# An attention and experts layer on one core: the loads of x go behind the stacks' transfers, and the gate's columns and k's exchange are made earlier

## The chip, the cores and the metric

One core of one Trainium2 chip. The time is the device time of one execution in microseconds (us). Engines: PE is TensorE, DVE VectorE, ACT ScalarE, POOL GpSimd, SP SyncE, which only issues transfers here. "SPq" and "ACTq" in rows are the instructions with which SP and ACT issue DMA transfers.

## What is computed

x has 16 batches of 256 tokens of 256 numbers. Attention has 16 heads of 16, with rotary embedding on q and k; then a residual and a layer norm; then 16 experts, of which each token takes the best two, a residual and a layer norm.

```python
q, k, v = heads(x @ q_w.T + q_b), heads(x @ k_w.T + k_b), heads(x @ v_w.T + v_b)
probs = softmax(einsum('bhqd,bhkd->bhqk', rope(q), rope(k)) * scaling)
x = layernorm(x + einsum('bhqk,bhkd->bhqd', probs, v) @ out_w.T + out_b)
p = sigmoid(x @ gate_w.T); w, idx = top_k(p / p.sum(-1), 2)
gate, up = split(einsum('th,ehf->etf', x, gate_up_proj))
y = einsum('eti,eih->eth', silu(gate) * up, down_proj)
x = layernorm(x + einsum('eth,te->th', y, combine(w, idx)))
```

## The kernel before

Each engine has its own program, and semaphores tie them. The attention stage is a software pipeline over iterations i = 0 to 21; a step with lag L works in iteration i on batch i - L. PE's order is written out by hand: each iteration has eight steps of two halves, and each half computes one head of `scores` (lag 3, L1022), one head of `max_scores` (lag 2, L1034), which finds the maximum of each row of scores, and then one unit of the table UNITS: `vv0` and `vv1` (v of batch i - 3, L1054) in step 0, `qk0` (q of batch i, L1049) in step 2, `qk1` (k) in step 4, `pv`, `tr`, `at`, `op`, `ps` in between. `pv2` is the last, behind head 15.

**From q and k to stacks.** PE fills q (j = 0) or k (j = 1). VectorE multiplies by the cosine (`turn_cos`, L746). ScalarE exchanges the halves (`exchange`, L546). `turn` multiplies these by the sine and adds (on POOL L434 and L438, for k of batches 0 and 1 on VectorE, L713 and L717). ScalarE rounds the result to bf16 (`high_plane`, L554), and `split` makes the two lower planes (POOL L444, L446, L448; for k of batches 0 and 1 VectorE, L722 to L726). `stack_plane` (L304 to L313) then copies the planes into `stacks`, three buffers, with 24 transfers for a batch, 12 for q and 12 for k. SP issues them in iteration i for batch i - 1; for batches 0 and 1 ScalarE issues six of them (`BY_ACT`). `max_scores(b, 0)` on PE waits for all 24 of its batch.

**SP's program** (L337 to L364) in iteration i: wait for `vv1` of batch i - 3, which PE makes in the same iteration; load xT of batch i + 1 (L341); wait until the scores of batch i - 4 are done; 12 transfers of q's stacks; wait until the residual has read xn; load xn of batch i - 3 (L350); 12 transfers of k's stacks; then a part of the experts' weights in iterations 0 and 4 to 7 (L357), or padding rows in 5 to 12 (L364). All leave in this order.

**The gate's columns.** The logits of the experts come with the matmuls of the output projection: `wv` and `wo` have 16 more columns each, made once. In order: PE computes the mean of the gate's weights (L1113, behind iteration 1's work), VectorE writes `wv`'s columns (L837), PE multiplies them by the output weights (`wog`, L1120) and computes the bias that v brings (L1124), VectorE writes `wo`'s columns and `bo_sb` (L841, L844), PE computes the gate's bias (`bog`, L1136 and L1139, in step 1 of iteration 2) and VectorE copies it (L859). `keep_warm` (L1101) runs matmuls whose result is not used. In VectorE's program L837 stands behind `turn(1, 1)`, which waits for ScalarE's `exchange(1, 1)`; ScalarE has `exchange(i, 0)` at head 5, `high_plane(i, 0)` at head 9 and `exchange(i, 1)` at head 10 of its own order.

Behind the pipeline follow the drain (iterations 16 to 21), the table of the experts' blocks, the experts over 79 blocks of 128 rows, and the sum of the answers with the second layer norm.

Of the kernel before, what the change touches and what calls it, by code (L numbers as in the profile page):

```python
# [86 lines left out]
def build(nc, x, xT, wqkT, wvT, woT, wo_rows, gateT, bqk, bv, bo, bo_rows, gup, down, const, pads, out):  # L87
# [8 lines left out]
    with ExitStack() as ctx:  # L96
# [225 lines left out]
        def _(sp):  # L322
# [14 lines left out]
            for i in range(ITERATIONS):  # L337
                if i >= 1 and runs(i + 1, 0):
                    if i >= 3:
                        sp.wait_ge(filled["vv1"], i - 2)  # L340
                    sp.dma_start(xT_b[:, (i + 1) % 4], xT_c[:, :, (i + 1) * S:(i + 2) * S]).then_inc(s_xT[(i + 1) % 4], 16)  # L341
                if runs(i, 1):
                    if i >= 4:
                        sp.wait_ge(s_score, H * (i - 3))
                    for l in range(3):
                        stack_plane(sp, i - 1, 0, l)
                if runs(i, 3):
                    if i >= 4:
                        sp.wait_ge(s_xb, i - 3)
                    sp.dma_start(xn[:], x_t[:, (i - 3) * ST:(i - 2) * ST, :]).then_inc(s_xn, 16)  # L350
                if runs(i, 1):
                    for l in range(1 if i - 1 in BY_ACT else 0, 3):
                        stack_plane(sp, i - 1, 1, l)
                for n, at in enumerate(WGU_AT):
# [168 lines left out]
        def _(act):  # L523
# [79 lines left out]
            for i in range(ITERATIONS):  # L603
                for head in range(H):
# [32 lines left out]
                    elif head == 5:  # L637
                        if runs(i, 0):
                            exchange(i, 0)
                    elif head == 8:  # L640
                        if runs(i, 4):
# [4 lines left out]
                    elif head == 10:  # L646
                        if runs(i, 2):
                            maxima_high(i - 2, 0)
                        if runs(i, 0):
                            exchange(i, 1)  # L650
                    elif head == 11:
                        if runs(i, 5):
                            first_expert(i - 5)
                    elif head == 12:
                        if runs(i, 2):
                            maxima_rows(i - 2, 0)
# [44 lines left out]
        def _(dve):  # L701
# [124 lines left out]
            dve.wait_ge(s_rot, 16)  # L826
            for i in range(ITERATIONS):
                if i - 1 in BY_DVE:
                    split(i - 1, 1)
                if i in BY_DVE:  # L830
                    turn_cos(i, 0)
                    turn_cos(i, 1)
                    turn(i, 1)
                if i == 1:
                    dve.wait_ge(s_mean, 1)
                    for k in range(KC):
                        V_.tensor_tensor(wv[:, k, D:D + E], ps_score[:, 0, 2, 0:E], gw[:, k, :],  # L837
                                         ALU.subtract).then_inc(s_gate, 1)
                if i == 2:
                    dve.wait_ge(s_wog, 1)  # L840
                    V_.tensor_copy(wo[:, :, D:D + E], ps_score[:, 0, 0, 0:KC * E].rearrange("p (c e) -> p c e", c=KC)  # L841
                                   ).then_inc(s_gate, 1)
                    dve.wait_ge(s_bias, 1)
                    V_.tensor_tensor(bo_sb[:], ps_score[:, 0, 2, :], bo_sb[:], ALU.add).then_inc(s_bo, 1)  # L844
                    setup()
                for head in range(H):
# [5 lines left out]
                    elif head == 4:  # L852
                        if runs(i, 5):
                            order_of_chances(i - 5)
                        if runs(i, 0) and i not in BY_DVE:
                            turn_cos(i, 0)
                        if i == 2:
                            dve.wait_ge(s_bog, 1)
                            V_.tensor_copy(bo_gate[:], ps_score[:, 0, 0, KC * E:KC * E + E]).then_inc(s_gate, 1)  # L859
                    elif head == 5:  # L860
# [150 lines left out]
        def _(pe):  # L1011
# [95 lines left out]
            for i in range(ITERATIONS):  # L1107
                if i == 2:
# [7 lines left out]
                    pe.wait_ge(s_gate, 2)  # L1116
                    pe.wait_ge(s_swap[1], 2)
                    for h in range(KC):
                        for k in range(KC):
                            mm = T.matmul(ps_score[:, 0, 0, h * E:(h + 1) * E], wo_turned[:, k, h * P:(h + 1) * P],  # L1120
                                          wv[:, k, D:D + E], start=(k == 0), stop=(k == KC - 1))
# [3 lines left out]
                    mm.then_inc(s_bias, 1)  # L1125
                    keep_warm(WARM_UP // 2)
                if i == 3:
# [4 lines left out]
                for step in range(8):  # L1132
                    if (i, step) == (2, 1):
                        pe.wait_ge(s_gate, 3)
                        for k in range(KC):
                            T.matmul(ps_score[:, 0, 0, KC * E:KC * E + E], bo_cols[:, k], wv[:, k, D:D + E],  # L1136
                                     start=(k == 0), stop=False)
                        for k in range(KC):
                            mm = T.matmul(ps_score[:, 0, 0, KC * E:KC * E + E], bv_cols[:, k], wo[:, k, D:D + E],  # L1139
                                          start=False, stop=(k == KC - 1))  # L1140
                        mm.then_inc(s_bog, 1)
                    for half in range(2):
# [166 lines left out]
```

## Time and profile before

| | us |
|---|---|
| runs | 619.0, 622.39, 621.99; median 621.99 |
| the profiled execution, its own time | 620.43 |
| its span, first to last instruction | 618.6 |
| PE busy | 535.2 (87%) |
| DVE busy | 394.8 (64%) |
| ACT busy | 341.6 (55%) |
| POOL busy | 380.8 (62%) |

The mean granted clock of TensorE is 0.939 of full speed. Matmuls are pipelined and their ends are modelled, so a busy PE is not PE at its peak; the idle time before an instruction, with what ended it, tells more. The page's chain of work is followed back from the last instruction, at each step to what released it.

### The profile page before, as it was taken

What the parts mean: (1) busy time and instruction counts of PE and PEld (TensorE: products, weight loads), DVE (VectorE), ACT (ScalarE), POOL (GpSimd) and SP (SyncE); (2) the same over time, 40 slices, a digit from 0 to 9 for tenths busy, and PEclk for the clock granted to TensorE, in tenths of its full rate; (3) what the DMA queues carried; (4) which work ended last, traced back from release to release, by engine and by line L of the source; (5) the groups of instructions that cost most, each with busy time, mean ns of one, the idle gap of its engine ahead of it and who ended that gap; (6) DMA issues with size and microseconds to landing.
All of it is one profiled execution on the core that took longest, in us unless ns stands there. A gap on an engine that the chain in (4) does not pass through costs nothing.

```text
span 618.6 us, 13674 instructions
## 1 busy us (share of the span) xinstructions
PE 535.2 (87%) x3803; PEld 399.0 (64%) x3803; DVE 394.8 (64%) x1187; ACT 341.6 (55%) x865; POOL 380.8 (62%) x471
## 2 busy tenths in 40 slices
PE   8288798999999999999999988834799999999792
PEld 7165475676676676667667665523588888887582
DVE  2467475987877887787787985333255555555372
ACT  2214565686687677667668864820355555542053
POOL 7525464587888887787888840653165655656253
PEclk9687898999999999999999997966799999999897
DMA  8731333455654454454354442116355555553893
GB/s 294 194 81 49 90 104 99 115 167 144 178 145 119 135 145 117 128 158 118 100 149 131 109 138 104 54 52 188 103 163 164 163 164 164 164 164 104 317 370 137
DMA packets 97864, 89.42 MB, mean 145 GB/s; under 512 B 8608, under 2 KB 88224, under 8 KB 97408
## 3 DMA queue, kind: packets, MB, share of 16 engines
q1 hardware_dynamic: 88464, 67.62, 37.2%
q0 software_dynamic: 6864, 18.82, 10.2%
q10 hardware_dynamic: 2464, 2.11, 1.2%
q8 instruction: 34, 0.56, 0.4%
q14 instruction: 38, 0.31, 0.2%
HBM read 40.08 MB, written 27.10 MB: 109 GB/s over the span
## 4 chain that ended last, share of the span: by engine, by line
PE 43%; SPq 30%; DMA 9%; issue 7%; POOL 4%; DVE 3%; ACT 1%; ACTq 1%; POOLq 0%; DVEq 0%
SPq L312 27%; PE ps_score L1188 11%; PE ps_unit L1202 6%; PE ps_unit L1054 5%; DMA stacks<-planes 5%; PE ps_max L1034 3%; PE ps_score L1022 3%; PE ps_score L1180 3%; PE ps_score L1215 2%; POOL xs_dram L426 2%; DVE negmax L731 2%; DMA stacks<-mT 2%; PE ps_max L1196 1%; PE ps_unit L1049 1%; SPq L350 1%
## 5 line engine op out<-in xcount | busy, mean ns | idle before, releaser
L731 DVE TENSOR_REDUCE negmax<-ps_max 128x2 f32<-128x512 f32 x256 | 173.3, 685 | 49.9 <-PE ps_max L1034 49.7
L535 ACT ACTIVATE probs<-ps_score 128x512 f32<-128x512 f32 x256 | 148.4, 597 | 46.9 <-PE ps_score L1022 46.2
L509 POOL DMA_INDIRECT ys_dram<-planes,answer_i x79 | 75.7, 959 | 71.3 <-issue 47.5
L1034 PE MATMUL ps_max<-stacks 96*128 96x256 bf16 x512 | 100.4, 278 | 21.7 <-DMA stacks<-planes 17.1
L1022 PE MATMUL ps_score<-stacks 98*128 98x256 bf16 x512 | 100.2, 278 | 4.4 <-DMA stacks<-mT 4.4
L1188 PE MATMUL ps_score<-wgu,V 128*128 x316 | 82.7, 385 | 0.0
L1022 PEld LDWEIGHTS ps_score<-stacks 98*128 98x128 bf16 x512 | 44.7, 99 | 48.5 <-issue 21.4
L426 POOL DMA_INDIRECT xs_dram<-x,slot_i x64 | 63.8, 996 | 16.8 <-issue 15.5
L1034 PEld LDWEIGHTS ps_max<-stacks 96*128 96x128 bf16 x512 | 48.4, 99 | 36.7 <-DMA stacks<-planes 20.7
L1049 PE MATMUL ps_unit<-xT_b,wqk 128*128 128x256 f32 x240 | 56.9, 380 | 1.2 <-DMA bqk_sb<-in_bqk 1.0
L1188 PEld LDWEIGHTS ps_score<-wgu,V 128*128 128x128 f32 x316 | 54.9, 194 | 4.5
L951 DVE COPY V<-ps_max 128x128 f32<-128x128 f32 x79 | 23.1, 292 | 52.9 <-PE ps_max L1196 52.9
L434 POOL TENSOR_TENSOR rope_b<-rope_b,cst 128x512 f32<-128x512 f32 x30 | 38.3, 1277 | 26.9 <-ACT rope_b L546 26.7
L444 POOL TENSOR_TENSOR rope_b<-rope_a,planes 128x512 f32<-128x512 f32 x30 | 34.7, 1158 | 29.7 <-ACT planes L554 29.7
L670 ACT COPY V<-ps_score 128x256 f32<-128x256 f32 x79 | 29.4, 372 | 39.7 <-PE ps_score L1180 39.6
L1049 PEld LDWEIGHTS ps_unit<-xT_b,wqk 128*128 128x128 f32 x240 | 43.1, 190 | 6.9 <-DMA bqk_sb<-in_bqk 1.2
L1202 PE MATMUL ps_unit<-stacks,V 128*128 x158 | 47.3, 381 | 0.0
L676 ACT ACTIVATE V<-ps_score 128x128 f32<-128x128 f32 x79 | 21.9, 278 | 40.8 <-PE ps_score L1188 40.8
L746 DVE SCALAR_TENSOR_TENSOR rope_a<-ps_unit,bqk_sb,cst 128x256 f32<-128x256 f32 x60 | 26.3, 480 | 26.4 <-PE ps_unit L1049 19.6
L438 POOL TENSOR_TENSOR rope_a<-rope_a,rope_b 128x512 f32<-128x512 f32 x30 | 38.1, 1270 | 4.6 <-POOL rope_b L434 0.4
L1054 PE MATMUL ps_unit<-wv,xT_b 128*128 128x272 f32 x128 | 39.3, 434 | 0.0
L546 ACT ACTIVATE rope_b<-ps_unit,bqk_sb 128x256 f32<-128x256 f32 x60 | 24.9, 464 | 24.9 <-DVE rope_a L746 18.2
(178 smaller groups left out, 1004.9 us busy)
## 6 DMA issues: line engine op xcount, KB each, us to landing
stacks<-planes SPq DMA_DIRECT2D x372, 64.0 KB
probs<-xs_dram SPq DMA_DIRECT2D x79, 129.0 KB, 2.2
xT_b<-in_xT SPq DMA_DIRECT2D x16, 256.0 KB, 3.0
wgu<-in_gup SPq DMA_DIRECT2D x8, 512.0 KB, 5.3
xn<-in_x SPq DMA_DIRECT2D x16, 256.0 KB
stacks<-ys_dram SPq DMA_DIRECT2D x3, 1024.0 KB, 11.7
wgu<-ys_dram SPq DMA_DIRECT2D x3, 1024.0 KB, 13.3
out<-x SPq DMA_DIRECT2D x6, 512.0 KB, 4.1
```

The source lines that it names most:

```text
L312: engine.dma_start(stacks[at:QROWS:2 * PAIRS, b % 3, j], planes[:, b % 2, 2 * j + half, l, :]).then_inc(s_stack[b % 3], 16)
L426: pool.indirect_dma_start(out=xs_dram, out_offset=bass.IndirectOffsetOnAxis(ap=slot_i[:, ST * b + t, k:k + 1], axis=0), in_=x1[:, ST * b + ...
L434: pool.tensor_tensor(rope_b[:, two], rope_b[:, two], c("sin").rearrange("p (c t) -> p c t", c=2), ALU.mult).then_inc(s_rope[j], 1)
L509: pool.indirect_dma_start(out=ys_dram, out_offset=bass.IndirectOffsetOnAxis(ap=answer_i[:, u4:u4 + 1], axis=0), in_=yb[:, u4, :], in_offse ...
L535: nc.scalar.activation(probs[:, pair % 4, 2 * (head % 2):2 * (head % 2) + 2], score_bank(b, head).rearrange("p (k t) -> p k t", k=ST), ACT ...
L731: V_.tensor_reduce(negmax[:, :, h // 8, h % 8], ps_max[:, h % 2], X, ALU.max, negate=True).then_inc(s_red, 1)
L1022: mm = T.matmul(score_bank(b, head)[:, kt * S:(kt + 1) * S], stacks[0:SROWS, b % 3, 1, head, kt * P:(kt + 1) * P], stacks[0:SROWS, b % 3, ...
L1034: mm = T.matmul(ps_max[:, head % 2, qt, :], stacks[0:QROWS, b % 3, 0, head, qt * P:(qt + 1) * P], stacks[0:QROWS, b % 3, 1, head, :], star ...
L1049: mm = T.matmul(part(b, j)[:, (n % 2) * S:(n % 2) * S + S], wqk[:, k, n * P:(n + 1) * P], xT_b[:, b % 4, k, :], start=(k == 0), stop=(k == ...
L1054: mm = T.matmul(unit(name)[:, 0:D + E], xT_b[:, b % 4, k, t * P:(t + 1) * P], wv[:, k, :], start=(k == 0), stop=(k == KC - 1))
L1188: mm = T.matmul(ps_score[:, 1, 2 * u, :], xgT[:, u, n, :], wgu_flat[:, n, bass.ds(offset[b], 2 * I)], start=(n == 0), stop=(n == KC - 1))
L1202: T.matmul(ps_unit[:, u, 0:D], interT[:, u, :], wdn_flat[:, bass.ds(offset.pop(b), D)], start=True, stop=True).then_inc(s_y, 1)
```

## The change

In SP's program the load of xT, and the load of xn, are placed behind both halves of the stacks' transfers, each with its wait. ScalarE exchanges k's halves for batches 0 and 1 right after q's. VectorE writes `wv`'s gate columns ahead of k's split of batch 0, and `wo`'s columns and `bo_sb` ahead of `turn(1, 1)`. On PE the gate's bias is computed before iteration 2 rather than in its step 1, in a bank that no one else uses there; `wog` goes to `ps_max`, the wait for k's exchange of batch 0 goes, and the second warm-up is 8 in place of 4.

```diff
             for i in range(ITERATIONS):
-                if i >= 1 and runs(i + 1, 0):
-                    if i >= 3:
-                        sp.wait_ge(filled["vv1"], i - 2)
-                    sp.dma_start(xT_b[:, (i + 1) % 4], xT_c[:, :, (i + 1) * S:(i + 2) * S]).then_inc(s_xT[(i + 1) % 4], 16)
                 if runs(i, 1):
                     if i >= 4:
                         sp.wait_ge(s_score, H * (i - 3))
                     for l in range(3):
                         stack_plane(sp, i - 1, 0, l)
+                if runs(i, 1):
+                    for l in range(1 if i - 1 in BY_ACT else 0, 3):
+                        stack_plane(sp, i - 1, 1, l)
+                if i >= 1 and runs(i + 1, 0):
+                    if i >= 3:
+                        sp.wait_ge(filled["vv1"], i - 2)
+                    sp.dma_start(xT_b[:, (i + 1) % 4], xT_c[:, :, (i + 1) * S:(i + 2) * S]).then_inc(s_xT[(i + 1) % 4], 16)
                 if runs(i, 3):
                     if i >= 4:
                         sp.wait_ge(s_xb, i - 3)
                     sp.dma_start(xn[:], x_t[:, (i - 3) * ST:(i - 2) * ST, :]).then_inc(s_xn, 16)
-                if runs(i, 1):
-                    for l in range(1 if i - 1 in BY_ACT else 0, 3):
-                        stack_plane(sp, i - 1, 1, l)
...
                     elif head == 5:
                         if runs(i, 0):
                             exchange(i, 0)
+                        if i in BY_DVE:
+                            exchange(i, 1)
...
-                        if runs(i, 0):
+                        if runs(i, 0) and i not in BY_DVE:
                             exchange(i, 1)
...
             for i in range(ITERATIONS):
+                if i == 1:
+                    dve.wait_ge(s_mean, 1)
+                    for k in range(KC):
+                        V_.tensor_tensor(wv[:, k, D:D + E], ps_score[:, 0, 2, 0:E], gw[:, k, :],
+                                         ALU.subtract).then_inc(s_gate, 1)
                 if i - 1 in BY_DVE:
                     split(i - 1, 1)
                 if i in BY_DVE:
                     turn_cos(i, 0)
                     turn_cos(i, 1)
-                    turn(i, 1)
                 if i == 1:
-                    dve.wait_ge(s_mean, 1)
-                    for k in range(KC):
-                        V_.tensor_tensor(wv[:, k, D:D + E], ps_score[:, 0, 2, 0:E], gw[:, k, :],
-                                         ALU.subtract).then_inc(s_gate, 1)
-                if i == 2:
                     dve.wait_ge(s_wog, 1)
...
                     V_.tensor_tensor(bo_sb[:], ps_score[:, 0, 2, :], bo_sb[:], ALU.add).then_inc(s_bo, 1)
+                if i in BY_DVE:
+                    turn(i, 1)
+                if i == 2:
+                    dve.wait_ge(s_bog, 1)
+                    V_.tensor_copy(bo_gate[:], ps_score[:, 0, 3, KC * E:KC * E + E]).then_inc(s_gate, 1)
                     setup()
...
                     keep_warm(WARM_UP)
                     pe.wait_ge(s_gate, 2)
-                    pe.wait_ge(s_swap[1], 2)
...
                     mm.then_inc(s_bias, 1)
-                    keep_warm(WARM_UP // 2)
+                    pe.wait_ge(s_bo, 1)
+                    for k in range(KC):
+                        T.matmul(ps_score[:, 0, 3, KC * E:KC * E + E], bo_cols[:, k], wv[:, k, D:D + E],
+                                 start=(k == 0), stop=False)
+                    for k in range(KC):
+                        mm = T.matmul(ps_score[:, 0, 3, KC * E:KC * E + E], bv_cols[:, k], wo[:, k, D:D + E],
+                                      start=False, stop=(k == KC - 1))
+                    mm.then_inc(s_bog, 1)
+                    keep_warm(WARM_UP)
```

## Rows read from the trace of the kernel before

**Rows 1.** The page: the chain's shares by line, and xT's transfers.
```profile
SPq L312 27%; PE ps_score L1188 11%; PE ps_unit L1202 6%; PE ps_unit L1054 5%; DMA stacks<-planes 5%; PE ps_max L1034 3%; PE ps_score L1022 3%; PE ps_score L1180 3%; PE ps_score L1215 2%; POOL xs_dram L426 2%; DVE negmax L731 2%; DMA stacks<-mT 2%; PE ps_max L1196 1%; PE ps_unit L1049 1%; SPq L350 1%
...
xT_b<-in_xT SPq DMA_DIRECT2D x16, 256.0 KB, 3.0
```
**Rows 2.** The waits: who waited for whom, us, times, longest.
```profile
PE ps_max L1034 <- DMA stacks<-planes: 17.1, 12, 4.1
```
**Rows 3.** The waits of SP's queue.
```profile
SPq L341 <- PE ps_unit L1054: 65.5, 12, 16.9
```
**Rows 4.** Timeline of SP, 213 to 233: start, duration, instruction.
```profile
214.07 0.37 SPq L341 DMA_DIRECT2D xT_b<-in_xT  x1
214.55 8.35 SPq L312 DMA_DIRECT2D stacks<-planes  x12
...
223.91 7.95 SPq L312 DMA_DIRECT2D stacks<-planes  x12
```
**Rows 5.** The chain in order of time: start, duration, what.
```profile
96.11 4.22 DMA stacks<-planes
...
231.25 2.60 DMA stacks<-planes
```
**Rows 6.** Timeline of PE: in brackets idle before, and what ended it.
```profile
74.38 0.61 PE L1034 MATMUL ps_max<-stacks 96*128 96x256 bf16 x2 [4.14 <-DMA stacks<-planes]
...
100.38 0.61 PE L1034 MATMUL ps_max<-stacks 96*128 96x256 bf16 x2 [2.77 <-DMA stacks<-planes]
...
123.41 0.39 PE L1034 MATMUL ps_max<-stacks 96*128 96x256 bf16 x2 [0.56 <-DMA stacks<-planes]
...
208.80 0.38 PE L1022 MATMUL ps_score<-stacks 98*128 98x256 bf16 x2
...
211.37 0.39 PE L1034 MATMUL ps_max<-stacks 96*128 96x256 bf16 x2 [0.65 <-DMA stacks<-planes]
...
216.53 1.89 PE L1049 MATMUL ps_unit<-xT_b,wqk 128*128 128x256 f32 x8
...
233.90 0.39 PE L1034 MATMUL ps_max<-stacks 96*128 96x256 bf16 x2 [1.48 <-DMA stacks<-planes]
...
322.37 0.39 PE L1034 MATMUL ps_max<-stacks 96*128 96x256 bf16 x2 [0.94 <-DMA stacks<-planes]
```
**Rows 7.** Windows: length, busy of PE, PEld, DVE, ACT, POOL; PEclk; DMA.
```profile
21.00:25.00 4.00, 0.00 (x0) 0.00 (x0) 0.00 (x0) 0.84 (x2) 2.13 (x2) 0.55 0.61 150
73.00:77.00 4.00, 2.62 (x8) 1.80 (x9) 0.69 (x1) 0.17 (x1) 0.00 (x0) 0.50 0.09 23
...
167.90:189.70 21.80, 20.90 (x179) 14.79 (x180) 17.39 (x48) 15.85 (x38) 18.07 (x22) 1.00 0.58 167
```
**Rows 8.** Timeline of all engines, the start to iteration 3.
```profile
13.06 12.44 SPq L312 DMA_DIRECT2D stacks<-planes  x18
...
13.41 3.70 PE L1101 MATMUL ps_max<-cst 128*128 128x256 f32 x16
...
15.30 1.47 POOL L448 TENSOR_TENSOR planes<-rope_b,planes 128x512 bf16<-128x512 f32 x1
...
16.43 5.27 ACTq L312 DMA_DIRECT2D stacks<-planes  x6
...
29.06 1.89 PE L1120 MATMUL ps_score<-wv,attn 128*128 128x16 f32 x8 [11.95 <-DVE wv L837]
...
35.58 0.60 PE L1034 MATMUL ps_max<-stacks 96*128 96x256 bf16 x4
...
49.75 0.58 PE L1022 MATMUL ps_score<-stacks 98*128 98x256 bf16 x2 [0.32 <-DMA stacks<-mT]
```
**Rows 9.** Timeline of POOL, 211 to 236.
```profile
212.35 0.19 POOL L468 TENSOR_SCALAR vareps<-moments 128x2 f32<-128x2 f32 x1 [1.00 <-DVE moments L785]
...
214.31 1.16 POOL L444 TENSOR_TENSOR rope_b<-rope_a,planes 128x512 f32<-128x512 f32 x1 [0.41 <-ACT planes L554]
...
231.62 1.26 POOL L438 TENSOR_TENSOR rope_a<-rope_a,rope_b 128x512 f32<-128x512 f32 x1
```

More of the change, by code:

```diff
@@ L832, in _ @@
                     turn_cos(i, 1)
-                    turn(i, 1)
                 if i == 1:
-                    dve.wait_ge(s_mean, 1)
-                    for k in range(KC):
-                        V_.tensor_tensor(wv[:, k, D:D + E], ps_score[:, 0, 2, 0:E], gw[:, k, :],
-                                         ALU.subtract).then_inc(s_gate, 1)
-                if i == 2:
                     dve.wait_ge(s_wog, 1)
-                    V_.tensor_copy(wo[:, :, D:D + E], ps_score[:, 0, 0, 0:KC * E].rearrange("p (c e) -> p c e", c=KC)
+                    V_.tensor_copy(wo[:, :, D:D + E], ps_max[:, 0, 0, 0:KC * E].rearrange("p (c e) -> p c e", c=KC)
                                    ).then_inc(s_gate, 1)
@@ L856, in _ @@
                             turn_cos(i, 0)
-                        if i == 2:
-                            dve.wait_ge(s_bog, 1)
-                            V_.tensor_copy(bo_gate[:], ps_score[:, 0, 0, KC * E:KC * E + E]).then_inc(s_gate, 1)
                     elif head == 5:
@@ L1116, in _ @@
                     pe.wait_ge(s_gate, 2)
-                    pe.wait_ge(s_swap[1], 2)
                     for h in range(KC):
                         for k in range(KC):
-                            mm = T.matmul(ps_score[:, 0, 0, h * E:(h + 1) * E], wo_turned[:, k, h * P:(h + 1) * P],
+                            mm = T.matmul(ps_max[:, 0, 0, h * E:(h + 1) * E], wo_turned[:, k, h * P:(h + 1) * P],
                                           wv[:, k, D:D + E], start=(k == 0), stop=(k == KC - 1))
@@ L1132, in _ @@
                 for step in range(8):
[L1133 to L1141, printed above, removed]
                     for half in range(2):
```

## The prediction

> **What bounds the kernel now.** I read the page first, then the waits, then the timelines of SyncE (SP) and TensorE (PE). The chain that ended last puts 27% of the span on SP's issue of the stacks' transfers (L312), more than on any line of PE [rows 1]. So in the attention stage two engines take turns. The waits say where they meet: PE stood 12 times, 17.1 us in all, before the first `max_scores` of an iteration because stacks had not landed [rows 2], and SP stood 12 times, 65.5 us, on `vv1` of the same iteration ahead of its load of xT (L341) [rows 3].
>
> One turn of the loop [rows 4]: xT is issued at 214.07, twelve stack transfers from 214.55, xn after them, twelve more from 223.91 to 231.86. The last lands 2.60 us after its issue [rows 5], and PE, idle for 1.48 us, starts the next iteration at 233.90 [rows 6]. Only then can `vv1` be made, which lets SP issue xT again. The ring is: stacks land, PE reaches `vv1`, xT, 24 stacks, land. SP, once through, is idle until `vv1` is made, and its transfers are never early. That PE is busy for 20.90 us of a period of 21.80 [rows 7] must not mislead: it does not set the period, though without the stalls it would.
>
> PE's own work per iteration: from 123.41 to 322.37 lie nine iterations, 198.96 us [rows 6]. The 12 stalls are 17.1 us, of which the first three are 4.14, 2.77 and 0.56 [rows 2, 6]; so nine are 9.6, and (198.96 - 9.6) / 9 = 21.0 us of work.
>
> **Part 1: SP's order.** Nothing is added or taken away; each iteration's xT and xn go behind the 24 stacks. SP then waits, before the stacks of i-1, only for the scores of i-4, that is for head 15 of PE's iteration i-1: its matmuls ended at 209.18 [rows 6], where the stacks went out at 214.55. From their start to 231.86 the 24 took 17.3 us with xn's 1.0 between [rows 4]; alone 16.3, and 2.6 to land, 18.9. They then land at 228.1 instead of 233.85. PE would want them at 211.37 (less a stall of 0.65, so about 210.7) + 21.0 = 231.7. The slack is 3.6 us, so in the steady state all of the stall goes, and even the slowest landing shown, 4.22 us [rows 5], fits. SP's turn is 16.3 + 0.5 (xT) + 0.9 (xn) and under 1 for pads or weights, some 18.5 us of 21.0, so SP itself isn't the next bound.
>
> What is behind: xT for the next iteration is now issued about 225.8 instead of 214.07, lands 3.0 us later [rows 1], 228.8, and is first read by `qk0`, 5.2 us into PE's iteration (216.53 against 211.37 [rows 6]), so at 231.7 + 5.2 = 236.9: 8.1 us to spare. xn is needed later still, by POOL, and its own wait, on the reading of the batch before, is over by then. Both cost nothing by that cover. The planes for the second twelve are ready: POOL's split of k begins at 214.31 [rows 9], and its last piece ended 3.1 us later, while the second twelve now begin at 209.2 + 8.35 = 217.6, and those of its last piece 6 us on.
>
> What is next late? POOL: from 212.35 to the end of the row at 231.62, 20.5 us, with 0.4 of idle [rows 9], 20.1 of work against 21.0. VectorE has 17.39 busy in a period of 21.8 [rows 7]. Nothing else reaches 21.0, but POOL has only 0.9 left.
>
> Steady sum: nine stalls, 9.6 us.
>
> **Part 2: the gate's columns and k's exchange.** Now PE stands idle from 17.1 to 29.06, at first with nothing due, then on `wv` by VectorE [rows 8]. VectorE makes it behind `turn(1, 1)`, which waits for ScalarE's exchange, which stands behind six DMA issues (16.43 to 21.70) and `high_plane(1, 0)` [rows 8]. So `wog` runs at 29.06, bias next, a short warm-up, and the first `max_scores` at 35.58. The change cuts this chain at both ends. The gate needs only the mean, which PE makes right ahead of its warm-up at 13.41 [rows 8]; by then VectorE is through turn(0, 1), whose exchange no longer stands behind `high_plane(0, 0)`. So `wv` stands about 14, and VectorE's split and turn_cos are over by 18. PE's warm-up ends at 17.1, `wog` at full clock takes half of the 1.89 shown after the clock had fallen [rows 7, 8], bias as much again, to 19.1; `bo_sb` at 19.6; `bog` to 20.8, warm-up of 3.7 [rows 8] to 24.5. VectorE's new waits (`s_wog`, `s_bias`) have turn(1, 1) queued behind them; ScalarE's exchange for it still stands behind six DMA issues of 5.27 us [rows 8] and isn't there before 20.9 either, so they cost nothing, at most 1 us, and k's stacks of batch 1 are wanted only in iteration 3. If this timetable is too quick by up to 3.8 us, PE's wait for the stacks, below, covers it.
>
> Then PE waits for the stacks of batch 0. SP issues their 18 from 13.06 to 25.50 [rows 8], which this change moves by nothing, and the last lands 2.6 to 4.2 later [rows 5]: 28.1 to 29.7. I take 28.3, as 2.60 is the commoner kind. The start of `max_scores` gains 7.3 us.
>
> Against this stands the clock. After PE's idle from 17.1, the stretch 21 to 25 has a mean granted clock of 0.55: it fell to 1.2 GHz about 4.3 us into the idle. In the idle of 4.14 before 74.38 it fell as well: the stretch 73 to 77 is wholly at 0.50 [rows 6, 7]. Here PE would idle 3.8 us (24.5 to 28.3), so I expect iteration 2 to begin at 1.2 GHz, where the kernel before ran it at 2.4. It is bound by VectorE's reductions apart from `qk0`, whose eight matmuls I put at 1.8 at full clock and twice that at half: 1.8 more. (16 matmuls of that size took 3.70 at full clock [rows 8].) So iteration 3 starts at 49.75 [rows 8] - 7.3 + 1.8 = 44.25, a gain of 5.5; from 3 (both of `qk` slow, late landing) to 7.5 (clock kept).
>
> A further doubt is POOL's add L438, on the path to SP's first stack; VectorE's turn(0, 1) now runs beside it. Where POOL ran beside VectorE's turn, L448 took 1.47 [rows 8] and L444, of the same shape and alone, 1.16 [rows 9]. So I reckon 0.3 for the doubt, inside the range. The Trainium skill, SBUF: State Buffer, "Who interferes with whom", says that a VectorE instruction with two inputs in SBUF and a GpSimd one that reads SBUF lock each other out for the whole instruction. By that rule the loser would stand about 1 us (L438 takes 1.26 [rows 9]) and the forecast be 0.7 later than by the row; the row shows a stretch of 0.3 and no standstill, so the trace doesn't bear the rule out in full.
>
> **Part 3: iterations 3 to 5.** SP reaches the stacks of batch 2 at about 39 (26 + 12.4 for batch 1 + xT), since it no longer waits for `vv1` of iteration 3, which began at 49.75 [rows 8]; they land about 58 and iteration 4 wants them at 44.25 + 20.5 = 64.7. The stalls of 4.14, 2.77 and 0.56 go: 7.5 us. With them goes the slow clock that they bring: iterations 4 and 5 worked 100.38 - 2.77 - 74.38 = 23.2 and 123.41 - 0.56 - 100.38 = 22.5 us [rows 6] where 21.0 is the work at full clock, so 2.2 + 1.5 = 3.7 us.
>
> **The sum.** 9.6 + 5.5 + 7.5 + 3.7 = 26.3 us. The profiled execution took 620.4 around a span of 618.6, so 594.1. The median of the runs, 622.0, lies 1.6 above it: 595.7. The drain, the experts and the output follow PE's last iterations and keep their length.
>
> **Rivals.** (a) Only the steady part comes: the stacks of batch 0 land late or iteration 2 runs at half clock throughout, and the start's 5.5 shrinks to nothing: 595.7 + 5.5 = 601. For it: PE idles again just there. Against: SP's issues end at 25.50 all the same. (b) A second wait takes the stall's place. POOL has 0.9 us per iteration; if its work or VectorE's chain to it stretches by 1.5, PE's period is 21.6 and 12 x 0.6 = 7 come back: 603. For: POOL waits 1.00 for VectorE's moments [rows 9], a sign of tight coupling. Against: iteration work was 21.0 after stalls of 0.56 and of 1.48 alike. (c) It doesn't do what it says: SP's wait for the scores, or the planes, hold the stacks where they were, and only the start's gain is had: 622.0 - 5.5 = 616.5. Against: both stand ready in the trace of before. (d) Slower: xT, now behind 24 transfers, comes too late for `qk0`, and PE stands there each time. It decides beyond the 8.1 us of slack; to lose 26 us and more over 13 iterations it would have to land about 10 us late, 13 after issue, where 3.0 is the median [rows 1]: 625.
>
> **Chances.** Forecast 0.70, (a) 0.13, (b) 0.10, (c) 0.03, (d) 0.02; 0.02 for the rest. The forecast's own bounds are 590 (the start gains 7.5, and a collision in the drain may go as well) to 599. To hold 8 in 10 the range takes in (a) and most of (b): 589 to 605. A measurement of this kernel can tell about 0.5%, 3 us, from no change. Faster by more: 0.95; within: 0.02; slower: 0.03.
>
> **What would show it.** In the profile after: no wait of PE for stacks<-planes from iteration 4 on; SP's stacks starting straight after PE's scores of head 15, and its L341 behind them, with no long wait; iterations of 21.0 us; the first `max_scores` near 28 and the first scores near 44, with a granted clock of 0.5 around 29; clock near 1.0 from 70 to 105. PE waits for POOL or VectorE between iterations would mean (b), a wait of `qk0` on xT (d). The number is wrong most likely by the start, if the clock stays up or the stacks come late.

## The result, and the profile after

The changed kernel takes 595.43 us (median of 4, 593.32 to 596.27) against 621.75 of the kernel before (median of 4): ratio 0.957, interval 0.952 to 0.962. That is 26.3 us faster; forecast was a time of 595.7. The profiled executions differ by 25.2 us (620.43 and 595.19), and their spans likewise (618.6 and 593.4). Runs more than 1.5% above the fastest run of their kernel count as slow and are left out of every median and ratio in this document.

The page of the changed kernel: engines (busy, share of the span, instructions), the granted clock in 40 slices, the chain by engine and by line, and the group of `max_scores`.
```profile
PE 532.4 (90%) x3811; PEld 398.6 (67%) x3811; DVE 406.4 (68%) x1187; ACT 341.0 (57%) x865; POOL 380.9 (64%) x471
...
PEclk9967999999999999999999989757999999999897
...
PE 62%; DVE 10%; DMA 8%; issue 7%; SPq 6%; POOL 4%; ACT 2%; ACTq 0%; POOLq 0%; DVEq 0%
PE ps_score L1189 12%; PE ps_unit L1052 8%; PE ps_score L1025 6%; PE ps_max L1037 6%; PE ps_unit L1203 6%; PE ps_unit L1057 5%; DVE negmax L733 4%; SPq L312 4%; DMA stacks<-mT 4%; PE ps_score L1181 3%; PE ps_score L1073 3%; PE ps_unit L1073 3%; DVE rope_a L748 2%; PE ps_score L1216 2%; PE ps_score L1090 2%
...
L1037 PE MATMUL ps_max<-stacks 96*128 96x256 bf16 x512 | 100.6, 279 | 9.4 <-DMA stacks<-planes 4.9
```
SP's issue of the stacks has all but left the chain: 4% where it was 27% [rows 1]. PE carries it now. Line numbers moved by two or three: `max_scores` is L1037, `scores` L1025, q's and k's fills L1052, `vv` L1057, xT L349, xn L353.

The waits of the changed kernel, PE's and then SP's.
```profile
PE ps_max L1037 <- DMA stacks<-planes: 4.9, 2, 4.7
...
PE ps_score L1025 <- DMA stacks<-mT: 3.9, 5, 2.0
```
```profile
SPq L312 <- PE ps_score L1025: 38.7, 13, 4.5
...
SPq L353 <- POOL xb L459: 25.9, 2, 19.1
```
Twelve waits of PE for stacks are two: 4.7 us before the very first `max_scores` and 0.2 in the drain [rows 2]. SP's long wait on `vv1` [rows 3] is gone; it now waits for the scores, which are done earlier. In place of the stalls stands a smaller wait that was not forecast, for the maxima's rows (`stacks<-mT`).

SP's timeline after, one turn: it answers to [rows 4].
```profile
214.63 16.32 SPq L312 DMA_DIRECT2D stacks<-planes  x24
230.99 0.47 SPq L349 DMA_DIRECT2D xT_b<-in_xT  x1
231.50 0.78 SPq L353 DMA_DIRECT2D xn<-in_x  x1
232.32 0.61 SPq L364 DMA_DIRECT2D xs_dram<-in_pads  x1
235.57 16.01 SPq L312 DMA_DIRECT2D stacks<-planes  x24
```
The period is 20.94 us, the 24 take 16.3 as reckoned, and SP idles 2.6 us before the second of these turns (1.8 before the first).

Where the time went, by the start of `vv0` in PE's iterations. The rows of PE's timeline for iterations 3 and 16, before and then after:
```profile
50.56 2.02 PE L1054 MATMUL ps_unit<-wv,xT_b 128*128 128x272 f32 x4
...
343.46 1.08 PE L1054 MATMUL ps_unit<-wv,xT_b 128*128 128x272 f32 x4
```
```profile
49.16 2.02 PE L1057 MATMUL ps_unit<-wv,xT_b 128*128 128x272 f32 x4
...
320.93 1.08 PE L1057 MATMUL ps_unit<-wv,xT_b 128*128 128x272 f32 x4
```

| iteration | before | after | gained so far | forecast |
|---|---|---|---|---|
| 3 | 50.56 | 49.16 | 1.4 | 5.5 |
| 6 | 123.64 | 110.47 | 13.2 | 16.7 |
| 16 | 343.46 | 320.93 | 22.5 | 26.3 |
| end | 618.6 | 593.4 | 25.2 | 26.3 |

So iterations 3 to 15 gave 21.1 us (7.5 + 3.7 + 9.6 = 20.8 forecast), the start 1.4 (5.5), and the drain 2.7 (none). The last two misses, 4.1 us too little and 2.7 too much, partly cancel.

The start of the changed kernel, in order of time; it answers to [rows 8].
```profile
5.62 3.77 PE L1052 MATMUL ps_unit<-xT_b,wqk 128*128 128x256 f32 x8 [0.98 <-DMA bqk_sb<-in_bqk]
...
12.88 1.27 POOL L438 TENSOR_TENSOR rope_a<-rope_a,rope_b 128x512 f32<-128x512 f32 x1
12.94 1.76 DVE L715 TENSOR_TENSOR rope_b<-rope_b,cst 128x512 f32<-128x512 f32 x1 [0.91 <-ACT rope_b L546]
14.83 12.87 SPq L312 DMA_DIRECT2D stacks<-planes  x18
...
22.34 3.70 PE L1104 MATMUL ps_max<-cst 128*128 128x256 f32 x16
...
30.77 1.03 PE L1037 MATMUL ps_max<-stacks 96*128 96x256 bf16 x4 [4.73 <-DMA stacks<-planes]
...
33.96 3.18 PE L1052 MATMUL ps_unit<-xT_b,wqk 128*128 128x256 f32 x8
...
40.27 3.43 PE L1052 MATMUL ps_unit<-xT_b,wqk 128*128 128x256 f32 x8
...
48.35 0.58 PE L1025 MATMUL ps_score<-stacks 98*128 98x256 bf16 x2 [0.30 <-DMA stacks<-mT]
```
Two things are to be seen. The first fill of q takes 3.77 us, where it took 1.99 in the profile of before, and puts all that follows 1.8 us later, SP's first stack at 14.83 with it. The profiles of both orders below show this fill now long and now short, so it is no effect of the change. And both fills of iteration 2 take over 3.1 us, where the forecast had only q's at half clock. The windows (PEclk is the third number from the end):
```profile
29.00:33.00 4.00, 1.87 (x8) 0.69 (x8) 2.38 (x6) 0.00 (x0) 0.95 (x3) 0.59 0.67 184
33.00:37.00 4.00, 3.81 (x13) 2.70 (x12) 1.79 (x3) 0.00 (x0) 0.00 (x0) 0.56 0.54 133
37.00:41.00 4.00, 2.46 (x13) 1.45 (x12) 3.79 (x8) 0.84 (x2) 1.86 (x2) 0.87 0.38 96
41.00:45.00 4.00, 3.36 (x13) 2.32 (x12) 1.75 (x4) 1.33 (x3) 3.10 (x4) 0.70 0.43 124
```
The granted clock falls to 1.2 GHz, comes back, and falls again within iteration 2.

### The profile page after: what moved, and what is told of

The parts are those of the page before. It is cut to its first block, busy times and chain, and to the rows that moved or that the text cites. A ratio compares the mean times of both kernels' runs of the same rounds, so it can differ in the third digit from the quotient of the medians.

```text
span 593.4 us, 13689 instructions
## 1 busy us (share of the span) xinstructions
PE 532.4 (90%) x3811; PEld 398.6 (67%) x3811; DVE 406.4 (68%) x1187; ACT 341.0 (57%) x865; POOL 380.9 (64%) x471
## 4 chain that ended last, share of the span: by engine, by line
PE 62%; DVE 10%; DMA 8%; issue 7%; SPq 6%; POOL 4%; ACT 2%; ACTq 0%; POOLq 0%; DVEq 0%
PE ps_score L1189 12%; PE ps_unit L1052 8%; PE ps_score L1025 6%; PE ps_max L1037 6%; PE ps_unit L1203 6%; PE ps_unit L1057 5%; DVE negmax L733 4%; SPq L312 4%; DMA stacks<-mT 4%; PE ps_score L1181 3%; PE ps_score L1073 3%; PE ps_unit L1073 3%; DVE rope_a L748 2%; PE ps_score L1216 2%; PE ps_score L1090 2%
## 5 line engine op out<-in xcount | busy, mean ns | idle before, releaser
L1037 PE MATMUL ps_max<-stacks 96*128 96x256 bf16 x512 | 100.6, 279 | 9.4 <-DMA stacks<-planes 4.9
L1025 PE MATMUL ps_score<-stacks 98*128 98x256 bf16 x512 | 99.2, 276 | 3.9 <-DMA stacks<-mT 3.9
L1025 PEld LDWEIGHTS ps_score<-stacks 98*128 98x128 bf16 x512 | 44.2, 98 | 47.3 <-issue 18.6
L426 POOL DMA_INDIRECT xs_dram<-x,slot_i x64 | 63.8, 996 | 16.9 <-issue 15.1
L1037 PEld LDWEIGHTS ps_max<-stacks 96*128 96x128 bf16 x512 | 48.8, 99 | 22.8 <-DVE negmax L733 9.6
L1052 PE MATMUL ps_unit<-xT_b,wqk 128*128 128x256 f32 x240 | 61.5, 402 | 1.2 <-DMA bqk_sb<-in_bqk 1.0
L434 POOL TENSOR_TENSOR rope_b<-rope_b,cst 128x512 f32<-128x512 f32 x30 | 38.3, 1278 | 21.9 <-ACT rope_b L546 21.6
L1052 PEld LDWEIGHTS ps_unit<-xT_b,wqk 128*128 128x128 f32 x240 | 46.3, 203 | 8.2 <-DMA bqk_sb<-in_bqk 1.2
L678 ACT ACTIVATE V<-ps_score 128x128 f32<-128x128 f32 x79 | 21.9, 278 | 40.5 <-PE ps_score L1189 40.5
L438 POOL TENSOR_TENSOR rope_a<-rope_a,rope_b 128x512 f32<-128x512 f32 x30 | 38.3, 1277 | 4.6 <-POOL rope_b L434 0.4
L1181 PE MATMUL ps_score<-cst,probs 128*128 128x128 f32 x158 | 30.9, 278 | 8.7 <-DMA probs<-xs_dram 8.5
```

The lines of the kernel that those rows point to most:

```text
L426: pool.indirect_dma_start(out=xs_dram, out_offset=bass.IndirectOffsetOnAxis(ap=slot_i[:, ST * b + t, k:k + 1], axis=0), in_=x1[:, ST * b + ...
L434: pool.tensor_tensor(rope_b[:, two], rope_b[:, two], c("sin").rearrange("p (c t) -> p c t", c=2), ALU.mult).then_inc(s_rope[j], 1)
L438: pool.tensor_tensor(rope_a[:, two], rope_a[:, two], rope_b[:, two], ALU.add).then_inc(s_rope[j], 1)
L1025: mm = T.matmul(score_bank(b, head)[:, kt * S:(kt + 1) * S], stacks[0:SROWS, b % 3, 1, head, kt * P:(kt + 1) * P], stacks[0:SROWS, b % 3, ...
L1037: mm = T.matmul(ps_max[:, head % 2, qt, :], stacks[0:QROWS, b % 3, 0, head, qt * P:(qt + 1) * P], stacks[0:QROWS, b % 3, 1, head, :], star ...
L1052: mm = T.matmul(part(b, j)[:, (n % 2) * S:(n % 2) * S + S], wqk[:, k, n * P:(n + 1) * P], xT_b[:, b % 4, k, :], start=(k == 0), stop=(k == ...
```

## The experiments

They ran in three groups, each on a chip of its own (numbers 8, 9 and 4; which one the result above comes from is not known), and each with runs of the kernel before. The kernel before is quicker there: medians 613.5, 616.4 and 614.5, single runs from 610.4 to 619.8. The changed kernel ran only in the second group and takes 594.9, ratio 0.966 (0.961 to 0.971), a gain of 21 to 22 us. The first group holds the experiments up to **xn between**, the second those from **the changed kernel again** to **all together**, the third the rest. Times are compared within a group; the times expected in the first group were reckoned from the 621.75 and 595.4 of the result, so there the gains and the traces decide.

**SP's order alone.** The kernel before with only the change in SP's program, the first hunk of the diff.

> The kernel before with SP's new order alone (xT and xn behind the 24 stack transfers); gate's columns and k's exchange as before. Theory: SP's wait for vv1 ahead of xT made all stalls of the loop, and the start was worth only the 1.4 us by which iteration 3 began earlier in the profile of the changed kernel (48.35 against 49.75). Then this kernel takes 595.4 + 1.4 = 597, within 1. Rival: the start is worth the 5.5 us of the prediction and something else in the changed kernel hid it: 601. Under both, PE has no wait for stacks from iteration 4 on.

Measured: 590.4 and 595.3 us, 592.8 in the middle (two more, 601.1 and 601.5, are left out), ratio 0.966 (0.959 to 0.973). In the profile `vv0` of iteration 3 is at 52.63, of 4 at 72.48, of 16 at 323.36, and from iteration 4 on no wait for stacks is left. Iterations 3 to 15 took 270.7 us; before, 292.9. The order alone brings the loop's gain. Two runs on another chip can't choose between the two theories. The profile only shows that this kernel has no gain at the start: its first fill is a long one, 3.78, and less these 1.8 us iteration 3 begins where it did before. What the start is worth is read from the other kernels below.

**The start alone.** The changed kernel with the first hunk of the diff undone.

> The changed kernel with SP's old order (xT first, xn between the halves); gate's columns and k's exchange early. Theory: 621.75 - 1.4 = 620.3, with the stalls of 4.1, 2.8 and then about 1 us before max_scores back, 17 us in sum. Rival: 621.75 - 5.5 = 616.3. The first max_scores should come near 30, PE idle about 4 us before it, and both q's and k's fills of iteration 2 take over 3 us in place of 1.9.

Measured: 613.4 us (3 runs, 608.0 to 613.5) against 613.5, ratio 0.997 (0.990 to 1.003). The profiled execution took 620.2 us at a mean clock of 0.936, where the other three had 0.947 to 0.955. The waits of PE in this kernel, 40 to 365:
```profile
PE ps_max L1037 <- DMA stacks<-planes: 18.5, 12, 4.4
```
All twelve stalls of the loop are back. The first fill was short here, and `vv0` of iteration 3 came at 47.10: on equal terms the start is worth 50.56 - 47.10 = 3.5 us, neither the 1.4 of the pair of profiles above nor the 5.5 of the forecast. In this execution it doesn't reach the end: the lead of 3.5 is 2.9 at iteration 5, 2.4 at iteration 9 and nothing from iteration 11 on, worn away in stalls that sum to 18.5 in place of 17.1 [rows 2]. The time can't be told from that of the kernel before. The interval takes in a gain of 6 us as well as a loss of 2, so neither of the expected gains, 1.4 and 5.5, is excluded, and that the start's lead is lost in the stalls is shown for the profiled execution alone.

**A fifth buffer.** The kernel before, SP's order kept, but xT's load no longer waits for the same iteration. Tables of the later stage share storage with tensors of the attention stage.
```diff
-        xT_b = sb("xT_b", [P, 4, KC, S])
+        xT_b = sb("xT_b", [P, 5, KC, S])
...
-                    if i >= 3:
-                        sp.wait_ge(filled["vv1"], i - 2)
-                    sp.dma_start(xT_b[:, (i + 1) % 4], ...)
+                    if i >= 4:
+                        sp.wait_ge(filled["vv1"], i - 3)
+                    sp.dma_start(xT_b[:, (i + 1) % 5], ...)
```

> The kernel before, its order of SP kept (xT ahead of the stacks, xn between), but xT_b with a fifth buffer, so that the load of batch i + 1 waits for vv1 of the iteration before (over long since). Small tables share storage with tensors of the attention stage to make room. Theory: the wait bounded the loop, not the place of the 256 KB transfer: as SP's order alone, 597, at most 1 more for xn between the halves. Rival: the xT and xn transfers ahead of the stacks delay their landing, and moving them is what brought the gain: above 605, with PE's waits for stacks left in part.

Measured: 598.7 us (593.4 to 601.2), ratio 0.974 (0.968 to 0.981), beside 0.966 (0.959 to 0.973) for the new order. Iterations 3 to 15 took 270.2 us, with the new order 270.7. The medians lie 6 us apart, the intervals overlap, and in the profiles the difference is behind the loop: iteration 17 took 21.4 us here and 18.0 there. PE's waits for stacks from 40 on:
```profile
PE ps_max L1033 <- DMA stacks<-planes: 0.6, 1, 0.6
```
That one is in the drain. This tells the two readings of the 27% apart: SP's queue wasn't too slow, it was let go too late. With xT's 256 KB still ahead of the stacks, and only its wait shortened, the stalls are gone.

**xn between.** The changed kernel with xn's load back between q's and k's stacks.

```diff
                     for l in range(3):
                         stack_plane(sp, i - 1, 0, l)
+                if runs(i, 3):
+                    ...
+                    sp.dma_start(xn[:], ...)
                 if runs(i, 1):
                     for l in range(1 if i - 1 in BY_ACT else 0, 3):
                         stack_plane(sp, i - 1, 1, l)
```

> The changed kernel, but xn again between q's and k's stacks. Theory: the stacks land 3.6 us ahead of need and xn takes 0.9 of it, so nothing in the loop; in iterations 15 and 16 SP waits there for the residual, up to 1 us. 595.4 to 596.4. Rival: xn's wait or its 256 KB was part of the bound: each iteration longer by about 0.5, 601.

Measured: 593.6 us (586.9 to 594.7), ratio 0.965 (0.958 to 0.972). The changed kernel has no run in the first group to set beside it, but no wait of PE for a transfer is left between iterations 4 and 15: xn's place cost nothing where it was. Iterations 5 to 7, 20.9 us each here, were 21.3, 21.9 and 21.3 in the changed kernel: a hint that moving xn had a price, taken up below.

**The changed kernel again**, with no edit, as a reference.

> The changed kernel itself, as the reference for the three beside it: 595.4 as before, within 2. Profiles so far differ at the very start: with a first fill of q of 3.8 us (at half clock) in place of 2.0 everything is 1.85 us later, in kernels of either kind. If that is chance, this profile may show either.

Measured: 594.9 us (6 runs, 593.6 to 598.4). This time the first fill is short (1.99) and `vv0` of iteration 3 at 47.18: again 3.4 us before 50.56. The slow fill comes and goes with the same code. Iterations 6 and 7 took 21.8 and 22.6 us. The trace of this kernel at 122 to 130:
```profile
122.85 0.45 SPq L349 DMA_DIRECT2D xT_b<-in_xT  x1
123.35 0.48 SPq L353 DMA_DIRECT2D xn<-in_x  x1
123.87 0.50 SPq L357 DMA_DIRECT2D wgu<-in_gup  x1
124.28 0.62 ACTq L562 DMA_DIRECT2D stacks<-mT  x1
...
129.60 0.39 PE L1025 MATMUL ps_score<-stacks 98*128 98x256 bf16 x2 [0.82 <-DMA stacks<-mT]
```
1 MB goes out within 1.5 us (256, 256 and 512 KB), and ScalarE's 8 KB of maxima's rows leave in the midst of it, 0.4 us behind the 512 KB. The next iteration's scores wait for them until 129.60, 5.3 us after their issue; in a quiet moment, at 46.22, the chain of the changed kernel shows 2.00 for the same transfer. In iteration 7 the 512 KB lead by 1.0 us, and PE waits 1.7. With xn between, the same two leave the other way round, and there is no wait:
```profile
124.48 0.62 ACTq L562 DMA_DIRECT2D stacks<-mT  x1
124.67 0.47 SPq L357 DMA_DIRECT2D wgu<-in_gup  x1
```

**A longer warm-up.** The changed kernel, with this edit ahead of iteration 2:
```diff
-                    keep_warm(WARM_UP)
+                    keep_warm(2 * WARM_UP)
```

> The changed kernel with the second warm-up twice as long (16 in place of 8), which fills the 4.5 us in which PE stands before the first max_scores. Theory: the start gave 3.3 and not 5.5 us because the granted clock was at half for both fills of iteration 2 (3.2 and 3.4 us in place of 1.9); with PE kept busy it stays up, and iteration 2, from the first max_scores to the first scores, takes 14.2 instead of 17.6 to 17.9: 3.5 us faster than the changed kernel, 592. Rival: iteration 2 is bound by VectorE's reductions and its longer chain, the clock hardly counts: no change.

Measured: 594.0 us against 594.9, 0.9 and within the spread. PE's idle before the first `max_scores` is down to 0.87 us, yet in the profile the clock fell all the same, just after 33, and the fills took 3.50 and 3.17. The idle as the only cause falls here: the clock drops without it. That it has a part isn't excluded. In the five profiles with 3.0 us or more of idle both fills are slow each time; in the six with the long warm-up, which leaves 0.5 to 2.1 us, both are slow in three, q's alone in two and neither in one.

**The experts' second weights later.** The changed kernel with the 2 MB load of `wdn` in iteration 18.
```diff
-                if i == B + 1:
+                if i == B + 2:
```

> The changed kernel with the 2 MB load of the experts' second weights issued one iteration later (18 in place of 17). Theory: in the drain this load runs into ScalarE's 8 KB transfer of the maxima's rows, for which PE then waits 2.0 us (4.1 in the kernel before); apart from it the wait is gone, and the time is 2 us shorter: 593.4. Rival: the drain is set by POOL's and VectorE's chain behind PE, and the wait is hidden: no change.

Measured: 588.9 us against 594.9: 6.0 us, three times what I expected. Between the profiles of after_again and wdn_later 5.0 of it lie in iteration 17. The drain of the changed kernel shows why: first its timeline, then its windows.
```profile
343.32 1.48 SPq L368 DMA_DIRECT2D stacks<-in_down  x1
344.38 0.62 ACTq L562 DMA_DIRECT2D stacks<-mT  x1
...
349.77 0.39 PE L1025 MATMUL ps_score<-stacks 98*128 98x256 bf16 x2 [2.02 <-DMA stacks<-mT]
```
```profile
350.00:355.00 5.00, 5.00 (x39) 3.08 (x37) 3.65 (x11) 3.32 (x7) 0.43 (x2) 0.66 0.76 274
```
The wait is 2.0, but the 5 us after it run at a mean clock of 0.66; with the load moved the same stretch is at 1.00. From `vv0` of iteration 17 to that of 18 PE took 20.4 us in the changed kernel, 22.3 in its second profile, where the wait was 2.4, and 17.3 with the load moved. The kernel before paid more still: 4.1 us of wait, 23.8 in all. The drain's 2.7 us of gain are this collision, milder in that execution; the second profile would have gained 0.5.

**All together.** The edits of xn_between, long_warm and wdn_later on the changed kernel.

> The changed kernel with xn between q's and k's stacks, the long warm-up and the late load of the experts' second weights. Theory: 3.5 + 2, and up to 1.8 of waits for the maxima's rows in iterations 5 to 7, which the profile with xn between did not show: 588 to 590. Rival: each hidden by another wait: 594 to 595.

Measured: 585.1 us (583.5 to 585.9), ratio 0.949 (0.945 to 0.954). That is 9.9 us under the changed kernel on the same chip, and 3 us under the lower bound of what I expected. Its profile has the full clock through iteration 2, which the long warm-up alone didn't show.

**Combined again**, with three variants of it on the same chip.

> The combined kernel once more (xn between q's and k's stacks, long warm-up, experts' second weights an iteration later), as the reference for the three beside it: 585, within 1.5. Its first profile had full clock through iteration 2, the profile of the long warm-up alone had not, with the same code there; so the theory that the clock is partly chance lets this profile show either: 14.6 us from the first max_scores to the first scores, or 17 to 18.

Measured: 586.5 us (584.0 to 590.0). In this profile q's fill took 3.14 and k's 1.89; in the first, both 1.89, with the same code. Iteration 3, from `vv0` to `vv0`, was 17.3 us here and 19.7 in the first. The 15.4 us from the first `max_scores` to the first scores are neither of the two values expected.

**Combined, xn behind.** The edit of xn_between undone.

> The combined kernel with xn behind both halves of the stacks, as in the changed kernel. Theory: there xT, xn and the 512 KB of the experts' first weights leave in one burst right ahead of ScalarE's transfer of the maxima's rows, PE waits for it in iterations 5 to 7, and these last 21.3 to 22.6 us in place of 20.9: 2 to 3 us slower than the combined kernel, 587 to 588. Rival: xn's place is nothing to the time, and the waits in the profiles were chance: 585.

Measured: 589.8 us (587.4 to 591.6), 3.3 slower than with xn between; iterations 6 and 7 took 21.8 and 21.5 us. So this half of the change has a price. Iterations 5 to 7 account for 1.6 us of it, 64.2 against 62.6. The rest of the difference between the two profiles, 4.1 us, is there before iteration 4, where this profile has both fills at the slow clock; nothing ties that to xn.

**Combined, xn behind, the weights between.** On the kernel just shown:
```diff
                         stack_plane(sp, i - 1, 0, l)
+                for n, at in enumerate(WGU_AT):
+                    ...
                 if runs(i, 1):
                     for l in range(1 if i - 1 in BY_ACT else 0, 3):
                         stack_plane(sp, i - 1, 1, l)
```

> As comb_xn_behind, but the experts' first weights (512 KB in each of iterations 4 to 7) are issued between q's and k's stacks. Theory: the burst's largest part is then over by the time of the maxima's rows, PE doesn't wait for them, the stacks still land in time (slack 3.6 us): as the combined kernel, 585, 2 to 3 us faster than comb_xn_behind. Rival: not the weights but xT and xn ahead of the rows make the wait: as comb_xn_behind.

Measured: 586.4 us (582.7 to 590.2), and iterations 5 to 7 at 20.9 with xn still behind, though both fills of iteration 2 are slow in this profile too (3.46 and 3.09). So the 512 KB ahead of the rows made the waits; moving xn had changed which of the two leaves first.

**Iteration 2 kept busy.** On the combined kernel, with two waits that hold the added matmuls back until k of batch 1 has been read:
```diff
                     keep_warm(2 * WARM_UP)
+                if i == 2:
+                    pe.wait_ge(s_swap[1], 4)
+                    pe.wait_ge(s_cos[1], 4)
...
                         if runs(i, 2):
                             max_scores(i - 2, 2 * step + half)
+                        if i == 2:
+                            T.matmul(ps_score[:, 1, 0, 0:P], ident, cst[:, 0:P], start=True, stop=True)
```

> The combined kernel with one more matmul of 128 columns in each half step of iteration 2 (its result isn't used), so that PE is busier where it otherwise waits for VectorE's reductions. Theory: the granted clock falls in iteration 2 because PE works in short bursts there, whatever went before; busier, it stays up, and the iteration takes 14.6 to 15.5 us in every execution: as the best executions of the combined kernel, a spread of the runs that is no wider, 583.5 to 585. Rival: the added 16 x 0.2 us lengthen the iteration, the clock isn't kept: 587.

Measured: 583.5 us (582.6 to 585.3), ratio 0.950 (0.946 to 0.954), 3.1 under the combined kernel. The windows of this kernel:
```profile
33.00:37.00 4.00, 3.58 (x17) 2.77 (x15) 1.60 (x4) 0.36 (x1) 0.00 (x0) 0.78 0.52 126
37.00:41.00 4.00, 3.74 (x24) 3.05 (x25) 3.18 (x7) 1.10 (x3) 2.57 (x3) 1.00 0.51 141
41.00:45.00 4.00, 3.17 (x25) 2.31 (x23) 4.00 (x8) 1.09 (x3) 3.83 (x4) 1.00 0.28 72
```
The combined kernel beside it (combined_again):
```profile
33.00:37.00 4.00, 3.42 (x11) 2.09 (x9) 1.73 (x5) 0.49 (x2) 0.00 (x0) 0.59 0.52 129
37.00:41.00 4.00, 3.46 (x20) 2.35 (x20) 3.40 (x8) 1.05 (x3) 2.70 (x3) 1.00 0.39 98
```
From 33 to 37 the clock was 0.78 and q's fill took 2.87; from then on it stays up, k's fill takes 1.89, and iteration 3 takes 17.3 us (19.5 in the changed kernel). But all of this after 37 the combined kernel shows as well, without the added matmuls. The first scores come 16.2 us after the first `max_scores` (14.6 and 15.4 in the two profiles of the combined kernel), so iteration 2 itself is no shorter for the 16 added matmuls, and the 14.6 to 15.5 expected in every execution missed. What speaks for the theory are the runs: they spread over 2.7 us where the combined kernel's spread over 6.0, and their mean granted clock is 0.962 to 0.970 where those had 0.948 to 0.965. In its first measurement, though, on another chip, the combined kernel had spread over 2.4 without them. So the added matmuls are worth 3.1 us here; that they work by keeping the clock up in iteration 2 is likely and not shown.

## Why the prediction was right, and where it wasn't

**The ring was right.** SP let go by the scores and not by `vv1` starts the stacks early enough: in the changed kernel they leave at 214.63, right behind head 15's matmuls, which end at 214.60. No stall for stacks is left from iteration 4 to 15, in any kernel with that order or with the fifth buffer. The terms of 7.5, 3.7 and 9.6 us, 20.8 together, measured 21.1 in the pair of profiles. Iterations without a disturbance last 20.9 us, forecast 21.0; SP's 24 issues take 16.3. That the slow clock of iterations 4 and 5 came from the stalls is borne out: iteration 4 takes 20.6 us and not 23.2.

**What hides the moved loads.** xT behind the stacks is late for nothing: no fill of q waits for it. xn's step failed. "Both cost nothing by that cover" looked only at who reads xn, and not at what its transfer stands beside: with xn behind, the 512 KB of weights leave ahead of the maxima's rows in iterations 6 and 7. Price, paid within the 26.3 us: 1.8 us of iterations 5 to 7 in the changed kernel, 2.6 in its second profile and 1.6 in comb_xn_behind. The 3.3 us between the medians of comb_xn_behind and combined_again hold more than that. SP's queue was followed to its end; ScalarE's transfers, which leave within the same microseconds, were not.

**POOL stays within the period.** Its adds and roundings take what they took, it still waits 1.00 for VectorE's moments at each turn, and the period is 20.9; rival (b) did not come. That POOL would be the next bound is argued and was not tested.

**The start: the mechanism was right, the size off.** The term was 5.5 and measured 3.2 to 3.7 in the four profiles of such a start that share the short first fill (`vv0` of iteration 3 at 46.90 to 47.37). The first `max_scores` came at 28.57 in after_again (forecast 28.3). The step that failed is the one after it: "`qk0`, whose eight matmuls I put at 1.8 at full clock and twice that at half: 1.8 more". q's fill and k's both ran at 1.2 GHz, and iteration 2, from first `max_scores` to first scores, took 17.8 us (28.57 to 46.38 in after_again), not 14.2 + 1.8. Nor is the idle ahead of it the whole reason, as long_warm showed. In the profiled pair a long first fill took another 1.8 us, which the change didn't bring.

**POOL's add.** I reckoned 0.3 us for L438 beside VectorE's turn. It took its 1.27 unstretched, while VectorE's multiply, started 0.06 us later, took 1.76. The second such multiply, at 22.68 and begun before POOL's add, took 1.13, and then it was the add that took 1.53. In both pairs the one that begins later pays the more. That is the direction that the Trainium skill, SBUF: State Buffer, "Who interferes with whom", gives: the first to issue has the ports. By a full block VectorE's multiply would have begun its work at 14.15 and ended no earlier than 15.1; it ended at 14.70, so the trace shows less than a full standstill. Nor is the size constant: the second multiply also began while POOL's L434 had 0.6 us to go, and was longer by 0.1 only. I had reckoned with the wrong engine as the one that pays. SP's first stack wasn't delayed, and the forecast not touched.

**The drain: wrong.** "The drain ... keep their length" left out that the 2 MB load and ScalarE's rows leave within about 1 us of each other, and that the wait and the slow clock behind it cost 3.1 and 5.0 us in two profiles for waits of 2.0 and 2.4. The changed kernel gained 2.7 us there by a milder collision; the median of the kernel without it is 6.0 lower. I had it only as a remark under the lower bound.

**The sum** came out within 0.3 us of the median because these misses have both signs: about 2 us too much for the start (4.1 in the profiled pair, which differs by 25.2) and 1.8 us of new waits for the maxima's rows (iterations 5 to 7 in the changed kernel, 64.4 us against 62.6 undisturbed) stand against 2.7 us in the drain and a little more from each iteration than forecast. The agreement is better than the working behind it.

**Left open.** On the chips of the experiments the kernel before took 613.5 to 616.4 and not 622 us, while the changed kernel, on the one of them where it ran, took the same 595. Its runs go roughly with their mean granted clock: 610.4 to 612.9 us at 0.949 to 0.952, 618.2 to 619.8 at 0.937, where the profile shown above has 0.939. No profile of the kernel before was taken there, so what kept the clock up isn't settled. Nor is what makes the first fill long in about half of the profiles.

## What to carry to other kernels

When a queue that only issues transfers takes a large share of the chain, look for the wait at the head of its turn: a fifth buffer and a new order gave the same loop, 270.2 and 270.7 us for 13 iterations, since neither made the queue faster but both let it start earlier. When a load is moved, list the transfers of all queues that then leave within the same few us, above all the small ones that an engine waits for; the 256 KB of xT had slack to spare here, the 8 KB behind such loads had none. A wait of 2.0 to 2.4 us cost PE 3 to 5 here, as the clock was slow behind it. And when one pair of profiles is compared, look whether they differ in something that comes and goes with the same code, as the 1.8 us of the first fill did.

## What the runs showed of the hardware

- Granted clock: it fell to half in iteration 2 (long_warm, 33 to 37 at a mean of 0.60) although PE was nowhere idle for more than 0.9 us just before; PE worked there in short bursts between VectorE's reductions. With the same code two profiles of the combined kernel show 1.00 and 0.59 between 33 and 37, and with matmuls added in between 0.78.
- After a wait of 2.0 us of PE the next 5 us (350 to 355) ran at a mean of 0.66 in the changed kernel, and at 1.00 in wdn_later, which has no such wait.
- Issue on SP: 16.3 us for 24 transfers of 64 KB or less, 0.68 us each, with no wait between them.
- A transfer of 8 KB issued within the same 1.5 us as 1 MB kept PE waiting until 5.3 us after its issue, against 2.0 us in a quiet moment.
